# Mixture-of-experts layer: expert outputs scattered to token order, weights fetched through a register, five of six choices summed on TensorE

## The diff under test

Every row of `slot_x` gets a tail of twelve numbers: the six slots of its token, and for each slot a number from which its place in token order follows. In the routed experts VectorE compares the tail with the number of the slot itself, four blocks at a time, and GpSimd works out from the hit the row of `picked`, a DRAM array in token order with six rows to a token; slots that hold no token get a row of their own behind it. GpSimd then scatters the outputs of each block to these rows by an indirect DMA. The weights of a block are now loaded by SyncE with a plain DMA, whose expert it reads from SBUF into a register; the rows of a block are loaded only once the tails of the ring before were used (`rows_known`).

The combine loads one plain tile of 128 rows of 6 KB for each 128 tokens. ScalarE scales the identity by each of five weights of the tokens, TensorE multiplies these five diagonals with the rows and sums them in PSUM, and VectorE adds the sixth choice and the sum. Normalisation goes by groups of four tiles.

```diff
+ROW = D + 2 * TOPK
...
+                dve.wait_ge(tailed, 1)
+                c.mark(v.tensor_copy(k.xn[:, :, D:D + TOPK], top8[:, :, 0:TOPK]))
+                c.mark(v.tensor_tensor(k.xn[:, :, D + TOPK:ROW], tail_base[:], top8[:, :, 0:TOPK], ALU.subtract))
+                c.join()
...
-                v.tensor_scalar(k.weight_row[:], block_of, float(P),
-                                k.iota_p[:, 0:1], ALU.mult, ALU.add).then_inc(widx_done, 1)
+                v.tensor_copy(k.block_expert[:], block_of).then_inc(widx_done, 1)
...
-                for b in range(SLOT_BLOCKS):
-                    wait(pool, y_done, b - RING + 1)
-                    pool.indirect_dma_start(w[b % RING][:], None, weights,
-                                            bass.IndirectOffsetOnAxis(ap=k.weight_row[:, b:b + 1], axis=0)
-                                            ).then_inc(w_in[b % RING], 16)
+                c = Chain(pool, pool_step)
+                nc.gpsimd.iota(own[:, 0, :], [[P, RING]], base=1, channel_multiplier=1,
+                               allow_small_or_imprecise_dtypes=True).then_inc(numbered, 1)
+                nc.gpsimd.iota(own[:, 1, :], [[P, RING]], base=T * TOPK, channel_multiplier=1,
+                               allow_small_or_imprecise_dtypes=True).then_inc(numbered, 1)
+                pool.wait_ge(numbered, 2)
+                for i in range(TURNS):
+                    for h in range(2):
+                        part = slice(h * HALF_RING, (h + 1) * HALF_RING)
+                        pool.wait_ge(hit_done, 2 * i + h + 1)
+                        nc.gpsimd.tensor_tensor(hit[:, part, :], hit[:, part, :], xr[:, part, D + TOPK:ROW], ALU.mult
+                                                ).then_inc(rows_known, 1)
+                        pool.wait_ge(rows_known, 2 * i + h + 1)
+                        c(nc.gpsimd.tensor_tensor(hit[:, part, 0:3], hit[:, part, 0:3], hit[:, part, 3:6], ALU.add))
+                        c.mark(nc.gpsimd.tensor_tensor(found[:, 0, part], hit[:, part, 0], hit[:, part, 1], ALU.add))
+                        c(nc.gpsimd.tensor_tensor(found[:, 1, part], hit[:, part, 2], own[:, 1, part], ALU.add))
+                        c(nc.gpsimd.tensor_tensor(found[:, 0, part], found[:, 0, part], found[:, 1, part], ALU.add))
+                        for j in range(h * HALF_RING, (h + 1) * HALF_RING):
+                            wait(pool, y_out[j], 16 * (i - 1))
+                        c.mark(nc.gpsimd.tensor_copy(row[:, i % 2, part], found[:, 0, part]))
+                        nc.gpsimd.tensor_scalar(own[:, :, part], own[:, :, part], float(RING * P), None, ALU.add
+                                                ).then_inc(hit_free, 1)
+                        c.join()
+                        for j in range(h * HALF_RING, (h + 1) * HALF_RING):
+                            pool.wait_ge(y_ready, done(i, j))
+                            pool.indirect_dma_start(scratch["picked"],
+                                                    bass.IndirectOffsetOnAxis(ap=row[:, i % 2, j:j + 1], axis=0),
+                                                    yo[j][:], None).then_inc(y_out[j], 16)
+                for j in range(RING):
+                    pool.wait_ge(y_out[j], 16 * TURNS)
...
+                def find(i, h):
+                    part = slice(h * HALF_RING, (h + 1) * HALF_RING)
+                    if not isinstance(i, int):
+                        dve.wait_ge(hit_free, i * 2 + (h - 1))
+                    nc.vector.tensor_tensor(hit[:, part, :], xr[:, part, D:D + TOPK],
+                                            view(own[:, 0, part], [[1, HALF_RING], [0, TOPK]]), ALU.is_equal
+                                            ).then_inc(hit_done, 1)
...
+                        if j and j % HALF_RING == 0:
+                            find(i, j // HALF_RING - 1)
...
-                def load(i, j):
-                    wait(sp, turned, done(i, j) - RING)
-                    settle(sp, sp_settled)
-                    sp.dma_start(xr[j][:].unsqueeze(1), blocks_of("slot_x")[:, bass.ds(i * RING + j, 1), :]
-                                 ).then_inc(x_in[j], 16)
-
-                def store(i, j):
-                    sp.wait_ge(y_ready, done(i, j))
-                    settle(sp, sp_settled)
-                    sp.dma_start(blocks_of("slot_out")[:, bass.ds(i * RING + j, 1), :], yo[j][:].unsqueeze(1)
-                                 ).then_inc(y_out[j], 16)
-
-                for j in range(RING):
-                    load(0, j)
-                with sp.Fori(1, TURNS) as i:
+                x_rows = scratch["slot_x"].rearrange("(b p) d -> p b d", p=P)
+                w_rows = io["experts"].rearrange("(e p) d -> p e d", p=P)
+
+                def load_x(i, j):
+                    if not isinstance(i, int) or i:
+                        sp.wait_ge(turned, done(i, j) - RING)
+                        sp.wait_ge(rows_known, i * 2 + (j // HALF_RING - 1))
+                        settle(sp, sp_settled)
+                    sp.dma_start(xr[:, j:j + 1, :], x_rows[:, bass.ds(i * RING + j, 1), :]).then_inc(x_in[j], 16)
+
+                def load_w(i, j):
+                    wait(sp, y_done, done(i, j) - RING)
+                    expert = sp.value_load(k.block_expert[0:1, bass.ds(i * RING + j, 1)], min_val=0, max_val=E - 1)
+                    sp.dma_start(w[j][:].unsqueeze(1), w_rows[:, bass.ds(expert, 1), :]).then_inc(w_in[j], 16)
+
+                def turn_in(i):
                     for j in range(RING):
-                        load(i, j)
-                        store(i - 1, j)
-                for j in range(RING):
-                    store(TURNS - 1, j)
-                for j in range(RING):
-                    sp.wait_ge(y_out[j], 16 * TURNS)
-
+                        load_x(i, j)
+                        load_w(i, j)
+
+                block_loop(sp, turn_in)
...
-        RING, GROUP, LATE = 4, 8, 2
+        RING, GROUP, LATE, DIAG = 4, 4, 2, 5
+        AFTER = GROUP + LATE + 1
...
-                for n in range(NT):
-                    wait(pool, summed, n - RING + 1)
-                    for j in range(TOPK):
-                        pool.indirect_dma_start(y[n % RING][:, j, :], None, scratch["slot_out"],
-                                                bass.IndirectOffsetOnAxis(ap=k.slot[:, n, j:j + 1], axis=0)
-                                                ).then_inc(y_in[n % RING], 16)
...
+                def last_choice(n):
+                    dve.wait_ge(y_in[n % RING], 16 * (n // RING + 1))
+                    v.scalar_tensor_tensor(out=k.x[:, n, :], in0=y[n % RING][:, DIAG, :],
+                                           scalar=k.choice_w[:, DIAG, n:n + 1], in1=k.x[:, n, :],
+                                           op0=ALU.mult, op1=ALU.add).then_inc(first_done, 1)
...
+                last_choice(0)
                 for n in range(NT):
-                    dve.wait_ge(y_in[n % RING], 16 * TOPK * (n // RING + 1))
-                    for j in range(TOPK):
-                        ins = v.scalar_tensor_tensor(out=k.x[:, n, :], in0=y[n % RING][:, j, :],
-                                                     scalar=k.choice_w[:, j, n:n + 1], in1=k.x[:, n, :],
-                                                     op0=ALU.mult, op1=ALU.add)
-                        if j < TOPK - 1:
-                            c(ins)
-                    ins.then_inc(summed, 1)
+                    if n + 1 < NT:
+                        last_choice(n + 1)
+                    dve.wait_ge(first_done, n + 1)
+                    dve.wait_ge(acc_done, n + 1)
+                    v.tensor_tensor(k.x[:, n, :], k.x[:, n, :], acc[n % 2][:, 0:D], ALU.add).then_inc(summed, 1)
                     dve.wait_ge(summed, n + 1)
...
+                for n in range(NT + AFTER):
+                    if n < NT:
+                        pe.wait_ge(y_in[n % RING], 16 * (n // RING + 1))
+                        pe.wait_ge(diag_ready, n + 1)
+                        wait(pe, summed, n - 1)
+                        for j in range(DIAG):
+                            ins = nc.tensor.matmul(acc[n % 2][:, 0:D], diag[n % 3][:, j, :], y[n % RING][:, j, :],
+                                                   start=(j == 0), stop=(j == DIAG - 1))
+                        ins.then_inc(acc_done, 1)
+                    if n >= AFTER:
+                        i = n - AFTER
+                        pe.wait_ge(xn_done, i + 1)
+                        wait(pe, evacuated, i - 1)
+                        for c in range(DC):
+                            ins = nc.tensor.transpose(tr[i % 2][:, c, :], k.xn[:, i, c * P:(c + 1) * P], k.ident[:])
+                        ins.then_inc(turned, 1)
...
+                def weigh(n):
+                    wait(act, acc_done, n - 2)
+                    for j in range(DIAG):
+                        ins = nc.scalar.activation(diag[n % 3][:, j, :], k.ident[:], ACT.Copy,
```

(75 more changed lines are left out.)

14 lines of the change are left out of this document (5 added, 9 removed).

## What the kernel has to compute

```python
def _L0_ffn_ref(x, gate_w, gate_bias, eg_w, eu_w, ed_w, ...):     # x: normalised, [T, 256]
    shared = silu(x @ sg_w.T) * (x @ su_w.T) @ sd_w.T
    scores = sigmoid(x @ gate_w.T) + gate_bias                    # 64 experts in 8 groups, best 4 groups kept
    ...
    topk_w, topk_i = lax.top_k(masked_scores, 6)
    topk_w = topk_w / (topk_w.sum(-1, keepdims=True) + 1e-08)
    comb = zeros((T, E)).at[arange(T)[:, None], topk_i].add(topk_w)
    h = silu(einsum('th,eih->eti', x, eg_w)) * einsum('th,eih->eti', x, eu_w)
    routed = einsum('eti,ehi,te->th', h, ed_w, comb)
    return shared + routed
...
xn = _layernorm(x)
x = x + _L0_attn_ref(xn, ...) + _L0_ffn_ref(xn, ...)              # state-space layer, then the experts
xn = _layernorm(x)
x = x + _L1_attn_ref(xn, ...) + _L1_ffn_ref(xn, ...)              # attention across channels, gated block
```

## Where the time went without the edit

| | us |
|---|---|
| median of 3 executions | 4300.77 |
| lowest, highest | 4299.62, 4305.11 |
| profiled execution | 4297.91 |
| its span in the trace | 4296.2 |

### Its profile

One profiled execution on the slowest core, in us unless ns is written; L12 is line 12 of the kernel. 1 busy time (PEld: TensorE's weight loads), 2 busy tenths in 40 slices (PEclk: granted clock), 3 DMA queues, 4 the chain that ended last, 5 costly groups with the idle time before them and its releaser, 6 DMA issues.

```text
span 4296.2 us, 78603 instructions
## 1 busy us (share of the span) xinstructions
PE 3675.1 (86%) x27777; PEld 3249.3 (76%) x27777; DVE 3339.4 (78%) x3764; ACT 1976.7 (46%) x2564; POOL 3567.3 (83%) x1937
## 2 busy tenths in 40 slices
PE   4375799920089999999999999999999999999999
PEld 3143688820068888888888888888888888888888
DVE  8644344436478988888988989899989988899887
ACT  1000233310045555555555555555555555555555
POOL 1675555567679999999999999999999999999997
PEclk8687899965589999999999999999999999999999
DMA  9221899964300000000000000000000000000000
GB/s 365 73 98 52 326 384 385 386 240 126 120 3 7 5 5 5 5 5 5 6 5 8 5 5 5 5 5 7 5 8 5 5 5 5 5 5 6 5 8 5
DMA packets 154902, 291.38 MB, mean 68 GB/s; under 512 B 22608, under 2 KB 116048, under 8 KB 154576
## 3 DMA queue, kind: packets, MB, share of 16 engines
q0 software_dynamic: 38912, 151.04, 9.7%
q1 hardware_dynamic: 115664, 135.80, 8.9%
HBM read 181.77 MB, written 104.99 MB: 67 GB/s over the span
## 4 chain that ended last, share of the span: by engine, by line
POOL 38%; issue 29%; PE 4%; DVE 1%; ACT 0%; POOLq 0%; DMA 0%; ACTq 0%; DVEq 0%
POOL at_s L1113 33%; POOL at_m L1097 2%; POOL at_fall L1093 2%; PE at_den L1329 1%; PE at_num L1329 1%; POOL at_m L1090 1%; PE at_work L1301 0%; PE at_work L1306 0%; DVE at_pv L1229 0%; PE at_misc L1359 0%; POOLq L1112 0%; DVE at_s L1221 0%; PE at_work L1317 0%; ACT at_s L1184 0%; PE at_misc L1353 0%
## 5 line engine op out<-in xcount | busy, mean ns | idle before, releaser
L1113 POOL TENSOR_TENSOR at_s<-at_s,at_m 128x2048 f32<-128x2048 f32 (+15 forms) x1024 | 2548.1, 2523 | 112.4 <-DVE at_s L1221 111.7
L1184 ACT ACTIVATE at_s<-at_s 128x2048 f32<-128x2048 f32 (+15 forms) x1024 | 1135.9, 1112 | 1256.4 <-POOL at_s L1113 1250.8
L1221 DVE TENSOR_TENSOR at_s<-at_q,at_kp 128x2048 f32<-128x2048 f32 (+15 forms) x1024 | 1310.7, 1280 | 315.5 <-PE at_den L1329 295.8
L1329 PE MATMUL at_den<-k_ident,at_s 128*128 128x128 f32 x10240 | 1289.7, 273 | 54.3 <-ACT at_s L1184 54.3
L1229 DVE TENSOR_TENSOR at_pv<-at_s,at_vp 128x2048 f32<-128x2048 f32 (+15 forms) x1024 | 1311.1, 1280 | 20.6 <-issue 8.7
L1329 PE MATMUL at_num<-k_ident,at_pv 128*128 128x128 f32 x10240 | 1285.1, 273 | 0.0
L1329 PEld LDWEIGHTS at_num<-k_ident,at_pv 128*128 128x128 f32 x10240 | 1161.0, 141 | 145.0 <-issue 122.7
L1329 PEld LDWEIGHTS at_den<-k_ident,at_s 128*128 128x128 f32 x10240 | 1156.0, 141 | 79.4 <-ACT at_s L1184 61.5
L678 POOL DMA_INDIRECT moe_w<-experts,e_weight_row x256 | 241.9, 945 | 194.4 <-PE moe_yp L705 173.8
L138 POOL DMA_INDIRECT slot_x<-e_xn,e_slot x192 | 218.3, 1137 | 151.6 <-DVE e_slot L358 87.6
L698 PE MATMUL moe_gu<-moe_xT,moe_w 128*128 128x128 f32 x2048 | 275.2, 278 | 13.6 <-DVE moe_xT L741 12.0
(11 more groups left out here) (219 smaller groups left out, 3344.1 us busy)
## 6 DMA issues: line engine op xcount, KB each, us to landing
slot_x<-k_region SPq DMA_DIRECT2D x16, 2048.0 KB, 23.4
moe_x<-slot_x SPq DMA_DIRECT2D x256, 128.0 KB, 5.0
slot_out<-moe_yo SPq DMA_DIRECT2D x256, 128.0 KB
xT<-cmb_xT SPq DMA_DIRECT2D x33, 128.0 KB, 2.1
at_xT<-xT SPq DMA_DIRECT2D x33, 128.0 KB, 2.0
e_x<-u SPq DMA_DIRECT2D x4, 1024.0 KB, 10.6
moe_w<-experts,e_weight_row POOLq DMA_INDIRECT x256, 6.2
x<-e_x SPq DMA_DIRECT2D x4, 1024.0 KB, 5.4
```

Of the source, the lines that this page charges most:

```text
L1113: nc.gpsimd.tensor_tensor(part(s_all, c), part(s_all, c), by_query(m[h][:], c), ALU.subtract).then_inc(sub_done, 1)
L1184: nc.scalar.activation(part(s_all, c), part(s_all, c), ACT.Exp, scale=C ** -0.5).then_inc(exp_done, 1)
L1221: v.tensor_tensor(part(s_all, c), by_query(q[h][:], c), by_key(kp[:], c), ALU.mult).then_inc(mult_done, 1)
L1329: ins = nc.tensor.matmul(dst[:, b * P:(b + 1) * P], buf[:, at:at + P], k.ident[:], start=(x == 0 and b == 0), stop=False, is_transpose=Tru ...
```

## Expected

GpSimd's gathers were taken to bound the combine, and a loop near 16 us each new ring of the routed experts. Combine -112 and experts +77 made -35 us, with some 10 us less for margin: 4255 us, range 4180 to 4335.

## Measured

Change in run time: +0.64%.

| | before | after |
|---|---|---|
| median, us | 4301.56 (4298.18 to 4306.15, 10 executions) | 4329.32 (4321.75 to 4337.74, 9 executions) |
| profiled execution, its span, us | 4297.91, 4296.2 | 4336.27, 4334.5 |

The ratio is 1.0064, with a 95% interval of 1.0053 to 1.0074: 28 us slower, where 46 us less was forecast. The profiled execution of after lies 7 us above its median, so the two traces differ by 38.3 us.

What follows compares the result with a forecast made beforehand.

Steps and rivals of the forecast that it cites:

- the second layer stays as it is: Second layer, behind the two changed stages: claimed to stay unchanged, so it adds no time to the forecast.
- The combine: Combine stage: 274 us of GpSimd gathers go, 112 us of tiles and about 50 us come; about 112 us removed.
- 50 us of queueing, overlap and ends: Combine: estimated extra for tiles queueing with second-layer weights, VectorE's weight conversion delaying sums, and head and tail not overlapped.
- the tile: Combine: ten TensorE matmul passes, 3.1 us, with two transposes some 3.5 us; 112 us for 32 tiles.
- The routed experts: Routed experts: ring of eight blocks goes from 13.6 us to near 16 us; 77 us more over thirty-two rings.
- register reads: Routed experts: SyncE's register reads, perhaps 2 us of the new loop of near 16 us to a ring.
- GpSimd's scatters and small operations: Routed experts: four scatters and seven small operations to every four blocks, 7.2 us, 14.4 us to a ring.
- The margin of 10 us: Whole kernel: some 10 us less, because the loads may gain with fewer transfers in flight.
- The other side as it was named: Dear register read, TensorE at 0.50 clock: routed experts 120 us more, combine saves 60, 4360 us; slower had chance 0.25.

## Afterwards

### Why the prediction was wrong

**The step that failed: "the second layer stays as it is".** The forecast counted the routed experts and the combine alone and took the second layer as unchanged, since none of its code is in the diff. In the traces it took 49.0 us longer (3162.0 against 3113.0), and this is the main cause of the slower kernel: with the loop of the second layer put back at its old place the changed kernel took 4287.45 us, 10 us less than before, and not 28 us more. The change adds 672 instructions to TensorE's program ahead of the second layer's loop, which runs over pairs of tiles. TensorE's instructions come in transfers of 16,384 bytes, 256 instructions, and the head of the loop moved from place 59 to place 219 of its 256. At each of 14 jumps back to it TensorE now runs 11 passes, stands 0.75 to 1.90 us, and runs the other 5 of a sequence that ran in one go before. In 11 of these 14 rounds the granted clock fell to 0.50 for 3.4 to 6.8 us, in 8 within the stand or right behind it and in 3 just ahead of it; before it fell in one. VectorE waits for TensorE there and GpSimd, which bounds the stage, for VectorE: its idle time grew from 112.4 to 161.5 us. A round with the stand alone is some 1.7 us longer than the 192.1 of before, one with a fall of the clock 3.3 to 5.2 us: over 14 rounds about 24 us for the stand and 30 for the clock (an estimate from the rounds' lengths; of these 54 us 49 remain, since before has a longer round too and the part ahead of the loop was 2.5 us shorter after).

Two runs show that the place of the code is the cause, and not the data, the moved buffers or anything else in the change. With the change and 96 idle instructions on TensorE, which put the head back at place 59, the second layer took 3112.2 us and the kernel 4287.45 (ratio 0.998 to before, 0.997 to 0.9989). Without the change and with 160 idle instructions, which put it at 219, the second layer took 3161.4 us and the kernel 4338.20 (ratio 1.0098, 1.0081 to 1.0115). By medians the place is worth 38 us with the change (28 above before, and 10 below) and 40 without it; the 49 come from profiled executions of which those at place 219 lie 7 and 13 us above their medians. That the stand is the wait for the next transfer of instructions is inferred: in the round read closest a transfer began 0.39 us behind the first of the 11 passes and took 0.88, and TensorE went on 1.5 us after it; in the two runs at place 59 no stand follows the first passes, in five at place 219 it follows exactly 11 of them at every jump. That the stand brings the clock down is inferred as well: the place raised the falls from 1 in 14 rounds to between 10 and 13, but some began ahead of the stand. Other places of the head were not tried.

The Trainium skill, "Runtime: NRT & Kernel Launch", section "Instruction fetch mechanics", says that a jump whose target isn't among the pages held makes the engine wait for a transfer, and that crossing a boundary of 16 KiB costs little, being mostly hidden. Both traces agree with the first so far as an idle time stands at each jump (1.61 us before, 2.03 after; it is put down to ScalarE, whose result was there 0.5 and 0.95 us before TensorE went on). If the stand is such a crossing, the second does not hold right behind a jump, where after shows 0.75 to 1.90 us.

**The combine: right in direction, mis-sized.** The forecast took away 274 us of gathers and put 112 us for 32 tiles at 3.5 us and 50 us of queueing, overlap and ends in their place, 112 us less. The stage became 82.9 us shorter. The term that was too small is the tile. It was priced by TensorE's passes at the full clock, 3.5 us, and took 5.9 us in the mean (187.6 us for 32 tiles) and 7.0 us in stretches at the 0.50 clock (one tile's products start at 1082.83, the next one's at 1089.84). Ten passes take 4.60 us there, and TensorE stands 1.97 us for ScalarE, which scales the next diagonals only behind a copy that itself waits for TensorE's transposes. With the scaling moved one tile ahead the combine took 189.9 us and TensorE waited for the rows, whose loads stood behind SyncE's stores of tiles that were not ready. With the stores moved two places back as well it took 145.4 us, 62 less than the change as it is, and 3.9 us to a tile (one execution of each). So the tile's price was near only once the chain of operations no longer went around through three engines.

**The routed experts: the size was right by luck.** The forecast was 77 us more, from a ring of eight blocks near 16 us, the length of a loop from the known rows through SyncE's issues, the landing and the comparison back to them, of which register reads were thought to take 2; the stage took 75.3 more, 16.3 us to a ring. What set the ring was not this loop. It was SyncE's issues one behind the other, 2.0 us in the mean to a block with the register read: SyncE never waited for the known rows. With the read taken out (the weights loaded were then those of another expert) a pair of issues took 1.2 us, SyncE waited 114.7 us for the known rows, and the stage took 467.0 us instead of 520.4, so the reads cost 53 us, 1.7 to a ring. Then GpSimd's scatters and small operations bind, at 14.0 us a ring in the stretch that was read and 14.6 in the mean, where 14.4 was forecast for them.

**The margin of 10 us** for fewer transfers in flight can't be told apart in the stages: with the part ahead of the routed experts 3 us shorter, they add up to 75.3 - 82.9 + 49.0 - 3.1 = +38.3 us in the two traces. Against the forecast of -46 that is 84 us (74 by medians), of which the second layer makes 49, the combine 29 and the margin most of the rest.

**The other side as it was named** was 4360 us through a dear register read and a low clock in the combine. Both were there, in smaller size: the routed experts took 75 us more instead of 120, and the combine still saved 83 us instead of 60. They alone would not have made the kernel slower: with the loop of the second layer put back by 96 idle instructions it has both, and took 4287 us.

### What to carry to other kernels

A stage that the diff leaves alone is compared all the same: when a change adds or removes instructions ahead of a long loop, look at the first microseconds behind each jump back for an idle time put down to "issue" and for the granted clock behind it, and shift the loop by some idle instructions before the change itself is blamed or praised. A difference of one per cent was nothing but this shift here, so a change of a few tens of microseconds in such a kernel is judged with the loop at the same place. A tile's time in a chain that runs through several engines is not the time of its busiest engine: follow what stands ahead of the next tile's operation in each in-order queue.

### What the runs showed of the hardware

- Idle instructions in one place, 96 or 160 of them, moved the time of a loop far behind them by 48 to 50 us in the traces: second layer 3162.0 against 3112.2 us with the change, 3113.0 against 3161.4 us without it. The medians of the kernel moved by 38 and 40 us, each against before beside it.
- With a wait of 1.57 to 2.21 us of TensorE at a jump and a stand of 0.46 to 1.93 us behind the next 11 passes, 10 to 13 of 14 rounds had 3.4 to 6.8 us at the 0.50 clock (five runs). With a wait of 1.57 to 2.21 us at the same jump and no stand, one of 14 had (two runs; in before it is at 1788 us, and the round takes 194.2 us).
- SyncE's read of one number from SBUF into a register, with the load that takes it as its index, adds some 0.8 us to a pair of issues: 1.78 to 2.40 us, 2.0 in the mean, against 1.2.
- GpSimd's scatter of 128 rows of 1 KB came every 1.26 us (0.96 busy, 0.30 "issue") in the run without the register read, and a small operation of 4 to 24 elements to a partition took 0.19 to 0.25 us.
